# Choosing, ranking and placing the experts' tokens in groups during the attention

**Profiler page.** One profiled execution on the slowest core, in us unless ns is written; L12 is line 12 of the kernel. 1 busy time (PEld: TensorE's weight loads), 2 busy tenths in 40 slices (PEclk: granted clock), 3 DMA queues, 4 the chain that ended last, 5 costly groups with the idle time before them and its releaser, 6 DMA issues.

```text
span 467.3 us, 13159 instructions
## 1 busy us (share of the span) xinstructions
PE 409.3 (88%) x4202; PEld 369.4 (79%) x4203; DVE 262.8 (56%) x706; ACT 234.4 (50%) x611; POOL 235.4 (50%) x576
## 2 busy tenths in 40 slices
PE   4899989999999999999977950189999999999992
PEld 3589879989899898998966840179899999999992
DVE  5865666677776777677644659623434343343431
ACT  2358867877787777877545320024242424333330
POOL 4035545765666666666634434633455555454332
PEclk9899989999999999999977885569999999999997
DMA  8964535546555555553231213134656454646520
GB/s 218 319 196 140 172 116 168 142 137 202 145 141 181 147 155 141 177 166 97 77 116 48 57 35 101 18 97 123 188 147 190 141 183 135 197 145 193 165 94 5
DMA packets 35632, 65.59 MB, mean 140 GB/s; under 512 B 5158, under 2 KB 23014, under 8 KB 35578
## 3 DMA queue, kind: packets, MB, share of 16 engines
q1 hardware_dynamic: 32360, 58.92, 42.0%
q0 software_dynamic: 3072, 5.76, 4.3%
q10 hardware_dynamic: 146, 0.22, 0.2%
HBM read 52.58 MB, written 13.03 MB: 140 GB/s over the span
## 4 chain that ended last, share of the span: by engine, by line
PE 77%; DVE 6%; issue 5%; POOL 4%; DMA 3%; ACT 2%; SPq 1%; POOLq 0%; DVEq 0%; ACTq 0%
PE p_ps L761 14%; PE y_ps L545 13%; PE p_ps L592 7%; PE s_ps L625 5%; PE s_ps L743 5%; PE y_ps L743 5%; PE j_ps L685 4%; PE p_ps L656 4%; PE o_ps L672 4%; PE p_ps L598 4%; PE s_ps L749 3%; PE y_ps L749 3%; DMA w_sb<-wtok 2%; PE j_ps L733 2%; PE p_ps L645 2%
## 5 line engine op out<-in xcount | busy, mean ns | idle before, releaser
L545 PE MATMUL y_ps<-weff,x_mem 121*128 121x193 f32 x400 | 70.9, 329 | 0.0
L761 PE MATMUL p_ps<-w_sb,qk_all 128*128 x384 | 69.4, 331 | 0.2 <-issue 0.2
L545 PEld LDWEIGHTS y_ps<-weff,x_mem 121*128 121x128 f32 x400 | 66.0, 192 | 0.6 <-issue 0.6
L761 PEld LDWEIGHTS p_ps<-w_sb,qk_all 128*128 128x128 f32 x384 | 61.6, 190 | 2.9 <-issue 1.1
L795 ACT ACTIVATE sq<-x_mem 121x1024 f32<-121x1024 f32 x25 | 51.6, 2075 | 0.7 <-DMA x_mem<-xcol 0.7
L893 ACT ACTIVATE qk_all<-y_ps,b_sb 128x128 f32<-128x128 f32 x96 | 26.6, 376 | 48.0 <-PE y_ps L749 48.0
L893 ACT ACTIVATE qk_all<-s_ps,b_sb 128x128 f32<-128x128 f32 x96 | 26.6, 376 | 44.2 <-PE s_ps L749 44.1
L839 ACT ACTIVATE pr<-pr 128x588 f32<-128x588 f32 x32 | 22.6, 705 | 50.4 <-DVE pr L1072 50.4
L1002 POOL DMA_INDIRECT out<-qk_all,s_at x32 | 32.3, 1008 | 29.4 <-POOL s_at L999 28.3
L991 POOL DMA_INDIRECT qk_all<-token_rows,g_at x32 | 31.9, 998 | 25.5 <-POOL g_at L988 25.5
L592 PE MATMUL p_ps<-xnT,wqkv_sb 97*128 97x128 f32 (+1 forms) x300 | 39.7, 281 | 5.2 <-ACT xnT L804 5.2
(11 more groups left out here) (166 smaller groups left out, 847.0 us busy)
## 6 DMA issues: line engine op xcount, KB each, us to landing
x_mem<-w SPq DMA_DIRECT2D x32, 576.0 KB
x_mem<-xcol SPq DMA_DIRECT2D x25, 512.0 KB, 4.0
token_embed<-emb SPq DMA_DIRECT2D x24, 292.0 KB, 2.3
vb<-token_embed SPq DMA_DIRECT2D x64, 73.5 KB
w_sb<-w SPq DMA_DIRECT2D x24, 192.0 KB, 3.0
w_sb<-wtok SPq DMA_DIRECT2D x8, 336.0 KB, 6.7
token_rows<-row SPq DMA_DIRECT2D x64, 39.0 KB
hin<-token_embed SPq DMA_DIRECT2D x64, 38.3 KB
```

The costliest lines, as they stand in the source:

```text
L545: pe.matmul(y[:, 0:DIM + 1], xt[b.ring][:, c, :], weff[:, c, :], start=(c == 0), stop=(c == CHUNKS - 1))
L761: mm = pe.matmul(out_ps[t.par][:, 0:DIM], hT[t.par][:, f, :], w2_sb[:, bass.ds(e, 1), f, :].rearrange("p e d -> p (e d)"), start=(f == 0), ...
```

**Starting point.**

| | us |
|---|---|
| median of 3 runs (lowest, highest) | 470.12 (464.75, 472.37) |
| the profiled execution, its span in the profile | 469.14, 467.3 |
| busy in the span: PE, DVE, ACT, POOL | 409.3, 262.8, 234.4, 235.4 |
| busy from 180 to 220: PE, DVE, ACT, POOL | 38.2, 29.6, 30.1, 25.8 |
| busy from 280 to 300: PE, DVE, ACT, POOL | 2.6, 15.5, 0.0, 10.1 |
| issue to landing of the embedding store (token_embed<-emb) | 2.3 |

**Computes.**

```python
h = tokens(x)                                   # 64 images x 49 patches = 3136 tokens of 192
h = h + attention(layernorm(h))                 # 12 heads of 16, 49 tokens each
xt = layernorm(h)
logits = xt @ Ws + bs                           # 8 experts
probs = softmax(logits, axis=-1)
routes, prob_max = argmax(probs, -1), max(probs, -1)
y = gelu(einsum('td,edf->etf', xt, W1) + b1)    # 192 -> 768 -> 192, per expert
y = einsum('etf,efd->etd', y, W2) + b2
out = y[routes] * prob_max[:, None]             # only the chosen expert is needed
h = h + out
```

**Change tried.** Pairs are taken in twelve groups (eight of 4, two of 2, four of 1). For each group VectorE picks the expert, ScalarE takes the exponentials, TensorE ranks the tokens among all earlier ones, and VectorE works out where each token goes: every expert has a region of 3200 rows in a DRAM list. GpSimd scatters (token number, 1/sum, row to gather) of each pair into that list. Behind the attention the counts give the order of the tiles beyond each expert's first, and SyncE reads 32 pieces of the list back. The normalised block is written by VectorE from mean and inverse deviation rather than by ScalarE, and two small GpSimd operations per block go. Two of four fillers at the attention's end go, 40 come behind the counts, and the Gelu table is called for early.

```diff
+ENDS = (4, 8, 12, 16, 20, 24, 26, 28, 29, 30, 31, 32)
+GROUPS = tuple(zip((0,) + ENDS, ENDS))
+LATE = 28
+def scatter_order():
+    order, at = {}, 0
+    for step in range(PAIRS + 4):
+        placed = [end for _, end in GROUPS if end - 1 + (7 if end <= LATE else 6) < step]
+        order[step] = range(at, min(at + (1 if step < PAIRS - 7 else 2), max(placed, default=0)))
+        at = max(at, order[step].stop)
+    return order, at
...
 SyncE, at tile 2
+                        sp.wait_ge(sorted_out, 16 * PAIRS)
+                        for e in range(EXPERTS):
+                            load_picks(e, 1, e * REGION, pick_in[e])
+                        sp.wait_ge(more_ready, 1)
+                        for i in range(MORE):
+                            at = sp.value_load(base[0:1, i:i + 1], min_val=0, max_val=SORTED)
+                            load_picks(EXPERTS + i, 1, at, more_in)
...
 TensorE
+            def rank(n, at):
+                first, end = GROUPS[n]
+                size = end - first
+                pe.wait_ge(ssub, min(at, PAIRS))
+                pe.wait_ge(r_oh, n + 1)
...
+                mm = pe.matmul(dst[:, 0:size], before_b[:, :], r_ohb[:, first:end], start=True, stop=False)
+                for lag in range(1, size):
+                    pe.matmul(dst[:, lag:size], valid_b[:, :], r_ohb[:, first:end - lag], start=False, stop=False)
+                mm = pe.matmul(dst[:, 0:size], valid_b[:, :], r_sums[:, n:n + 1].to_broadcast([128, size, EXPERTS]),
+                               start=False, stop=True)
...
-                    if p.n >= ALONE:
+                    if ALONE <= p.n < PAIRS - 2:
                         keep_busy(p)
...
-            place(INDEX, o_ps, index_ready, index_placed)
+            pe.matmul(count_ps, valid_b[:, :], r_sums[:, len(GROUPS)], start=True, stop=True).then_inc(counted, 1)
+            for i in range(40):
+                pe.matmul(pt_ps[i % 2][:, 384:512], ident, ident, start=True, stop=True)
...
-                        place(PROB, o_ps, prob_ready, prob_placed)
...
 ScalarE
-                if b := block(-1):
-                    first_norm(b)
...
+                if (n := group_at(step[0], 6)) is not None:
+                    route_exps(n)
...
+            act.activation(gelu_table[:], cst[:, C_EPS], ACT.Gelu)
...
 GpSimd
+            def sort_rows(p):
+                pool.wait_ge(rows_placed, group_of(p) + 1)
+                pool.wait_ge(blank_in, 16)
+                pool.wait_ge(named_set, 1)
+                pool.indirect_dma_start(sorted_dram[:, :], bass.IndirectOffsetOnAxis(ap=sorted_at[:, p:p + 1], axis=0),
+                                        named[:, p, :], None, bounds_check=SORTED - 1, oob_is_err=False)\
+                    .then_inc(sorted_out, 16)
...
+                for p in order.get(step[0], ()):
+                    sort_rows(p)
...
 VectorE
+                dve.tensor_scalar(xn[b.par][:], emb[b.ring][:, 0:DIM], mv1[:, 0:1], rs1[:, 0:1],
+                                  ALU.subtract, ALU.mult).then_inc(xn_done, 1)
...
                 if p := pair(-4):
                     residual(p)
+                if now is not None:
+                    top_logit(now)
+                if then is not None:
+                    choose(then)
+                if p := pair(0):
+                    top_scores(p)
+                if placing is not None:
+                    offset(placing)
                 if p := pair(0):
                     shift_scores(p)
...
+                if (n := late_group_at(step[0], 6)) is not None:
+                    place_late(n)
+                if (n := late_group_at(step[0], 5)) is not None:
+                    choose_late(n)
+            def choose_late(n):
+                top_logit(n)
+                shift_logits(n)
+                weigh_choices(n)
+                top_choice(n)
+                choose(n)
+                count_choices(n)
+                add_choices(n)
+            def place_late(n):
+                offset(n)
+                own_offset(n)
+                position(n)
+                place_rows(n)
```

More of the change, by code:

```diff
@@ L106 @@
 C_IDENT = _columns(128)
-C_IOTA = _columns(128)
 C_BEFORE = _columns(128)
+C_ORDER = _columns(MORE)
+C_AHEAD = _columns(MORE)
+C_BASE = _columns(EXPERTS)
+C_START = _columns(EXPERTS)
+C_NEXT = _columns(EXPERTS)
+C_EXPERT = _columns(EXPERTS)
 C_PARITY = _columns(2)
 C_FIRST = _columns(EXPERTS)
-C_PAIR = _columns(PAIRS)
+C_ROWID = _columns(PAIRS)
 C_MEAN = _columns(1)
 C_VALID = _columns(1)
-C_JUNK = _columns(1)
-C_TOKEN = _columns(1)
 C_PICK = _columns(1)
@@ L168, in attention_steps, with group_at, late_group_at, group_of @@
             pair += 1
-def tiles_loop(eng, body):
+def group_at(step, lag):
+    return next((n for n, (_, end) in enumerate(GROUPS) if end <= LATE and end - 1 + lag == step), None)
+def late_group_at(step, lag):
+    return next((n for n, (_, end) in enumerate(GROUPS) if end > LATE and end - 1 + lag == step), None)
+def group_of(p):
+    return next(n for n, (_, end) in enumerate(GROUPS) if p < end)
+def scatter_order():
[5 more added lines that the diff above has]
+    return order, at
+def tiles_loop(eng, body, table_ready):
     for i in range(-2, 3):
         body(fixed_steps(i, TILES))
+    eng.wait_ge(table_ready, 1)
     with eng.Fori(0, (TILES - 8) // 8) as j:
@@ L229, in build @@
         emb = [sb(f"emb{i}", [128, EMBED_ROW + 2 * DH]) for i in range(4)]
-        bn1, mv1, ve1 = (sb(n, [128, k]) for n, k in (("bn1", 6), ("mv1", 2), ("ve1", 1)))
-        rs1, nm1 = ([sb(f"{n}{i}", [128, 1]) for i in range(2)] for n in ("rs1_", "nm1_"))
+        bn1, mv1, ve1, rs1 = (sb(n, [128, k]) for n, k in (("bn1", 6), ("mv1", 2), ("ve1", 1), ("rs1", 1)))
         bn2, ve2 = sb("bn2", [128, 6]), sb("ve2", [128, 1])
         sd1 = [sb(f"sd1_{i}", [128, 1]) for i in range(4)]
-        minus1 = sb("minus1", [128, 1])
         xn = [sb(f"xn{i}", [128, DIM]) for i in range(2)]
@@ L273, in build @@
         r_ohb = sb("r_ohb", [128, PAIRS, EXPERTS], BF16)
+        r_total = sb("r_total", [128, len(GROUPS), EXPERTS])
+        r_sums = sb("r_sums", [128, len(GROUPS) + 1, EXPERTS], BF16)
         before_b = sb("before_b", [128, 128], BF16)
         valid_b = sb("valid_b", [128, 128], BF16)
[L276 to L279, removed]
+        one1 = sb("one1", [128, EXPERTS])
+        r_off = sb("r_off", [128, PAIRS, EXPERTS])
+        r_pos4 = sb("r_pos4", [128, PAIRS, EXPERTS])
+        r_posf = sb("r_posf", [128, PAIRS])
+        sorted_at = sb("sorted_at", [128, PAIRS], U32)
+        named = sb("named", [128, PAIRS, 3])
+        pick = sb("pick", [128, TILES, 3])
+        blank = sb("blank", [128, SORTED // TILE + 1, 3])
+        base = sb("base", [128, MORE], I32)
         r_cnt = sb("r_cnt", [128, EXPERTS], I32)
@@ L364, in build @@
         r_step = sem("r_step")
[L365 to L369, removed]
+        r_shifted, r_exp, r_oh, r_summed, r_rank, rows_placed = (
+            sem("r_shifted"), sem("r_exp"), sem("r_oh"), sem("r_summed"), sem("r_rank"), sem("rows_placed"))
+        counted, blank_set, blank_in, sorted_out = sem("counted"), sem("blank_set"), sem("blank_in"), sem("sorted_out")
+        more_ready, more_in, named_set = sem("more_ready"), sem("more_in"), sem("named_set")
+        pick_in = [sem(f"pick_in{i}") for i in range(EXPERTS)]
         w1_in = [sem(f"w1_in{i}") for i in range(2)]
@@ L384, in apart, with expert_of @@
             eng.sem_inc(waited[0 if eng is nc.vector else 1], 1)
[L386 to L392, removed]
+        def expert_of(eng, t):
+            if isinstance(t.n, int) and t.n < EXPERTS:
+                return t.n
+            return eng.value_load(eid[0:1, bass.ds(t.n, 1)], min_val=0, max_val=EXPERTS - 1)
         block = ctx.enter_context(nc.Block())
@@ L440, in block_body @@
                 if (b := block(0)) and is_first(b):
+                    sp.wait_ge(blank_set, 2)
+                    sp.dma_start(sorted_dram.rearrange("(p a) v -> p a v", p=128), blank[:]).then_inc(blank_in, 16)
+                if (b := block(0)) and is_first(b):
                     load_first_layer()
@@ L445, in block_body, with load_picks @@
                     load_second_layer(b)
+            def load_picks(first, count, at, done):
+                sp.dma_start(pick[:, first:first + count, :],
+                             sorted_dram[bass.ds(at, count * TILE)].rearrange("(a p) v -> p a v", a=count)).then_inc(done, 16)
             def embeddings_stored(p):
@@ L687, in project @@
                 mm.then_inc(pj_mm, 1)
+            def rank(n, at):
[3 more added lines that the diff above has]
+                pe.wait_ge(r_oh, n + 1)
+                at_least(pe, r_summed, n)
+                at_least(pe, rows_placed, n)
+                dst = rank_ps.rearrange("p (a e) -> p a e", e=EXPERTS)
+                mm = pe.matmul(dst[:, 0:size], before_b[:, :], r_ohb[:, first:end], start=True, stop=False)
[3 more added lines that the diff above has]
```

(226 more changed lines are left out.)

161 lines of the change are left out of this document (56 added, 105 removed).

**Effect.** The kernel now needs 6.5% more time.

The changed kernel takes 497.91 us, median of 4 runs (495.43 to 501.11), against 469.43 (464.75 to 472.37) for the kernel before: a ratio of 1.065, 95% interval 1.053 to 1.076. Faster was forecast, 462.7.

The account below looks back on a forecast made before the run. TensorE was taken to set the attention's pace. Gains of 12.0 us (6.6 routing, 3.9 probabilities, two fillers at half of 1.5 each) less costs of 3.6 and 1 gave net 7.4: 470.1 becomes about 462.7 us, range 453 to 473.

Parts of the forecast that it names:

- One read of the sorted list, 2.3 us.: Between last logits and first expert tile: after the last scatter, a single read of the list, 2.3 us, within the 12.6.
- the unlikely case: GpSimd's scatters in the attention nearer 2 us each, delaying the last logits some 8 us; about 482 us; slower by over 2%: 0.12.
- the last five steps: Attention's last five pair steps, into which ten of GpSimd's 32 scatters, at least 1.0 us each, were planned.
- the slow case: Scatters nearer 2 us each queue up, VectorE's fuller queue stalls TensorE's scores; about 482 us; slower by over 2%: 0.12.
- the strongest way to the other side: Counter-case: GpSimd's scatters nearer 2 us each, last logits some 8 us late; about 482 us; slower by over 2%: 0.12.
- counted as 4.3: Last scatter behind the attention: 1.0 us of issue and 3.3 to land.
- The step of 3.5 us: Attention's last five pair steps: each taken to last about 3.5 us, with ten scatters planned into them.
- The serial routing shrinks by 6.6 us: Between last logits and the first expert tile: about 12.6 us in place of 19.2, a gain of 6.6.
- the prediction counted 6: Behind the last logits: last group's small VectorE operations and ranking matmuls about 3 us, earlier late groups about 3 more.
- the 3.9 us of the probabilities: Second expert tile: placing the probabilities held it 3.9 us; this was to go entirely.
- Two fillers less bring 1.5 us.: Attention's end: two of four fillers go, 1.5 us each, half counted because VectorE's late groups fill that time.
- Small operations on VectorE and the ranking matmuls cost 4.6 us.: In the attention: about 50 small matmuls cost TensorE 3.6 us; VectorE's operations ahead of ScalarE's awaited subtraction add 1.

**Why the prediction was wrong.**

The prediction said 462.7 us, 7.4 less than before; measured were 497.9, 28.5 more. The main cause is two waits made by the order in which instructions were queued, neither of them in the predicted sum: GpSimd's scatters inside the attention steps (the last pair's scores come 12.8 us late, and 1.0 with the scatters left out), and SyncE's 32 reads of the sorted list ahead of the third tile's weights, 14.3 us in which TensorE stood still. With the scatters moved and half of the reads on another queue, and nothing left out, the kernel takes 474.9 (467.5 to 475.1), not told apart from the kernel before; that undoes the slowdown, and no gain is shown.

- *"One read of the sorted list, 2.3 us."* This is the step that failed first. The first read did land in 2.6 us. But the change issues 32 reads one after the other, 0.98 us each, and SyncE issues the weights behind them. The diff shows it: the reads stand in front of the load of tile 2. With 16 of the reads put on ScalarE's queue, and nothing else changed, the stall vanished and the time fell to 489.1. The Trainium skill (DMA: Bandwidth & Descriptors, Issuing engines are not separate DMA queues) says that issuing from several engines saves only the time on the sequencer, usually small relative to the DMA itself; the trace agrees that this time was saved, but here it was not small: a read of 1.5 KB landed 1.6 to 3.7 us after its issue, and the reads overlapped, while the 32 issues one behind the other took 31.5 us.

- *GpSimd's scatters cost only in the unlikely case, and only in the last five steps.* The other step that failed. The prediction took TensorE for the pace of the attention from busy times (38.2 of the 40 us from 180 to 220, GpSimd 25.8) and gave the scatters inside the attention no term in its sum. But the scatter was put between the division of a pair and the token deviation of the next block, and VectorE's queue waits for that deviation with ready scores behind it. A chain around GpSimd and VectorE, about 9 us long where TensorE had needed 7.9, became the clock of the attention. With the scatters left out the last scores came within 1.0 us of the kernel before; with the same scatters placed behind the deviation instead of in front of it pair 27's scores came within 0.3 us of the kernel before, where the changed kernel was 14.9 late, and the time fell to 486.8. The lower granted clock of TensorE (0.91 from 140 to 180, 1.00 before and with the scatters moved) came with its waits and went with them. The waits pass from engine to engine because the queues keep their order: the Trainium skill (TensorE: Matmul & The Clock Gate, Architectural detail) calls the queues of ScalarE, VectorE and GpSimd strict first-in first-out, and the trace agrees: in one step VectorE's embedding waits 2.52 us for GpSimd and starts at 185.05, and the maximum of the scores, ready at 185.24, starts behind it at 186.49.

- *Chance and price of the slow case.* The prediction did name the scatters as the strongest way to the other side, at 482 us, but as a pile-up behind the last pairs. Part of that happened: from the last scores to the first tile 39.8 us passed with the scatters moved, and 31.9 with them left out, so about 8 us go to the scatters at the end, the issue and landing of the last one, which the prediction had counted as 4.3, among them. The step of 3.5 us that it used there stands in none of the rows that it names: the logits of pairs 28 to 30 came 2.5 to 3.4 us behind the pair before them in the kernel before, and 4.4 to 5.1 in the changed one.

- *The serial routing shrinks by 6.6 us, and the 3.9 us of the probabilities go.* The first held in its sum, partly by luck: from the last logits to the first tile it took 19.9 us instead of 27.2, 7.3 less. But the last group's places were there 2.9 us behind the last logits, where the prediction counted 6; then the last scatter waited 4.3 us, which the prediction did not count, for those queued before it on GpSimd; its issue and landing took 2.4 and the first read 2.6. The second gave less: 6.1 us from the first tile's start to the second's instead of 8.4, 2.3 less.

- *Two fillers less bring 1.5 us.* Missed: from the last scores to the last logits it took 19.0 us instead of 14.7, and 16.5 with the scatters left out, where TensorE waits for VectorE's late groups (3.0 us in one wait). The fillers' own share was not measured.

- *Small operations on VectorE and the ranking matmuls cost 4.6 us.* Too high: with all of them in place and no scatters, about 1.0 by the last scores.

**What to carry to other kernels.**

Before moving work into an engine's free time, look for what stands behind the new instruction in that engine's queue and who waits for it; a free quarter of the engine's time says nothing if the next instruction closes a loop with another engine. Where one operation costs GpSimd 1 us, put it in front of a wait which that engine has anyway. And count the transfers that a queue must issue ahead of the next tile's weights: the weights wait for their number times the issue time, not for the landing of the first one.

**What the runs showed of the hardware.**

VectorE's normalisation of a block takes 0.37 us by itself, but 1.19 us when it runs beside GpSimd's division, and then ends 0.12 us behind it (changed kernel, timeline):

```profile
172.42 1.18 POOL L977 TENSOR_TENSOR pr<-pr,rden 128x588 f32<-128x588 f32 x1
...
172.53 1.19 DVE L1192 TENSOR_SCALAR xn<-emb,mv,rs 128x192 f32<-128x192 f32 x1
...
181.04 0.37 DVE L1192 TENSOR_SCALAR xn<-emb,mv,rs 128x192 f32<-128x192 f32 x1
```

The Trainium skill (SBUF — State Buffer, Who interferes with whom) describes a pair of SBUF ports that VectorE and GpSimd share and that one of them holds for a whole instruction; these rows look like that, and no run here tested it. ScalarE wrote this block before; moving it cost nothing visible in the steps up to pair 12.

The span ends 6.5 us after the start of the last scatter to the output in the kernel before and in the run without the scatters into the list, and 9.1 us after it in the four others, which issue 32 more indirect transfers. The 2.6 us were not followed further.
